# Writing out the loops over pairs of steps in a two-layer Mamba-2 kernel

## The edit

`walk` no longer emits a loop. Each engine's program holds the slots from -8 to the last one after another, 138 in all, and every wait compares with a constant. A slot no longer carries a loop counter. The work of a slot, its order and its waits are as before.

```diff
         class Slot:
-            def __init__(self, q0, steps):
+            def __init__(self, q0):
                 self.k = q0 % SLOTS
-                self.s = q0 // SLOTS + steps
+                self.s = q0 // SLOTS
...
-        LOOP_FROM = 2
-
-        def walk(eng, slot):
-            for q in range(-SLOTS, LOOP_FROM):
-                slot(Slot(q, 0))
-            for b in range(B):
-                first = b * G * SLOTS + LOOP_FROM
-                with eng.Fori(0, G // 2 - 1) as i:
-                    for d in range(2 * SLOTS):
-                        slot(Slot(first + d, 2 * i))
-                for q in range(first + (G - 2) * SLOTS, first + G * SLOTS):
-                    slot(Slot(q, 0))
+        def walk(slot):
+            for q in range(-SLOTS, NSLOT + 2):
+                slot(Slot(q))
...
         def par_loads(sl, d):
-            return 16 * ((sl.q0 // SLOTS + d) // 2 + 1) + 8 * sl.steps
+            return 16 * ((sl.s + d) // 2 + 1)
...
-            walk(pe, slot)
-            feed_forward(Slot(END, 0), None, turn, multiply)
+            walk(slot)
+            feed_forward(Slot(END), None, turn, multiply)
```

More of the change, by code:

```diff
@@ L190, in build @@
         class Slot:
-            def __init__(self, q0, steps):
+            def __init__(self, q0):
                 self.k = q0 % SLOTS
-                self.s = q0 // SLOTS + steps
+                self.s = q0 // SLOTS
                 self.b = min(max(q0 // SLOTS, 0) // G, B - 1)
                 self.par = (q0 // SLOTS) % 2
-                self.q0, self.steps = q0, steps
+                self.q0 = q0
                 self.prev = 1 <= q0 <= NSLOT
@@ L205, in at @@
             def at(self, d):
-                return Slot(self.q0 + d, self.steps)
+                return Slot(self.q0 + d)
             def n(self, per_slot=1):
@@ L386, in slot @@
                     sp.dma_start(sign_raw, sign_d.rearrange("(k p) o -> p k o", p=P)).then_inc(sign_ld, 16)
-            walk(sp, slot)
+            walk(slot)
             for n in range(B * U):
@@ L603, in split_w @@
                     act.activation(whi[:, j % RING], wraw[:, j % RING], ACT.Copy).then_inc(w_hi, 1)
-            split_w(Slot(-SLOTS, 0), Slot(-SLOTS, 0).tiles())
+            split_w(Slot(-SLOTS), Slot(-SLOTS).tiles())
             input_hi(0)
@@ L743, in conv_tile @@
                 return xs[p][:, j] if j < XT else bc[p][:, j - XT]
-            walk(act, slot)
-            feed_forward(Slot(END, 0), None, turn, None)
+            walk(slot)
+            feed_forward(Slot(END), None, turn, None)
         @block.gpsimd
@@ L770, in _ @@
             norm_root(0)
-            split_w(Slot(-SLOTS, 0))
+            split_w(Slot(-SLOTS))
             masked = pool.to_reg(MASKED)
@@ L843, in ffn_norm_root @@
                 pool.tensor_tensor(nrs[:, u], nrs[:, u], mhalf[:, 0:1], ALU.pow).then_inc(ffn_root, 1)
-            walk(pool, slot)
+            walk(slot)
         @block.vector
@@ L1118, in slot @@
                     mean_square(sl.at(-1))
-            walk(dve, slot)
-            feed_forward(Slot(END, 0), None, turn, add_ffn)
+            walk(slot)
+            feed_forward(Slot(END), None, turn, add_ffn)
 def kernel(L0_attn_hidden_states, L0_attn_in_proj_w, L0_attn_conv_w, L0_attn_conv_b, L0_attn_dt_bias, L0_attn_D,
```

## The computation

```python
def _L0_attn_ref(hidden_states, in_proj_w, conv_w, conv_b, dt_bias, D, norm_w, out_proj_w):
    proj = hidden_states @ in_proj_w.T
    gate, xBC, dt = jnp.split(proj, [INTER, INTER + CONV_DIM], axis=-1)
    ...                       # causal conv of 4 taps over time, then silu
    x, Bm, Cm = jnp.split(xBC, [INTER, INTER + NG * SS], axis=-1)
    y = _ssd(x.reshape(...), Bm.reshape(...), Cm.reshape(...), D, dt, dt_bias)   # chunked scan, 4 chunks of 128
    yg = y.reshape(Bsz, S, INTER) * jax.nn.silu(gate)
    ...                       # each of 8 groups divided by its root mean square
    return out @ out_proj_w.T

x = x + _L0_attn_ref(_layernorm(x), ...)          # x is 2 x 512 x 512
x = x + einsum(_layernorm(x), sign) * softplus(scale)
```

## Baseline

| | |
|---|---|
| time, median of 3 (range) | 1697.96 us (1695.5 to 1698.32) |
| profiled execution, its span | 1701.98 us, 1700.2 us |
| instructions in the profile | 32046 |
| busy: TensorE matmul, VectorE, ScalarE, GpSimd | 96%, 83%, 69%, 60% |
| chain that ended last, by kind | PE 78%, DVE 7%, ACT 6%, issue 5%, POOL 2%, DMA 1% |
| DMA queues marked instruction | 89 and 93 packets, 1.46 and 0.76 MB |

### Profiler output for the unedited kernel

One profiled execution on the slowest core, in us unless ns is written; L12 is line 12 of the kernel. 1 busy time (PEld: TensorE's weight loads), 2 busy tenths in 40 slices (PEclk: granted clock), 3 DMA queues, 4 the chain that ended last, 5 costly groups with the idle time before them and its releaser, 6 DMA issues.

```text
span 1700.2 us, 32046 instructions
## 1 busy us (share of the span) xinstructions
PE 1626.4 (96%) x9812; PEld 1291.3 (76%) x9812; DVE 1410.4 (83%) x2055; ACT 1169.2 (69%) x2255; POOL 1027.1 (60%) x1039
## 2 busy tenths in 40 slices
PE   5989999999999999999999999999999999999888
PEld 4767878678777877777787877868777787877666
DVE  5769797887979889795978979788897979889696
ACT  3486867667676676767667686766868577686752
POOL 2357576566755676664766666566675666667452
PEclk9999999999999999999999999999999999999999
DMA  3563233334233342424333333333333333333221
GB/s 117 151 163 107 99 120 109 121 102 137 89 102 126 102 137 89 139 93 152 131 102 120 105 121 112 103 119 97 129 112 109 104 111 124 103 130 106 77 98 38
DMA packets 104710, 191.48 MB, mean 113 GB/s; under 512 B 28496, under 2 KB 31696, under 8 KB 104016
## 3 DMA queue, kind: packets, MB, share of 16 engines
q1 hardware_dynamic: 104528, 189.26, 34.8%
HBM read 183.45 MB, written 5.77 MB: 111 GB/s over the span
## 4 chain that ended last, share of the span: by engine, by line
PE 78%; DVE 7%; ACT 6%; issue 5%; POOL 2%; DMA 1%; SPq 0%; DVEq 0%; ACTq 0%; POOLq 0%
PE proj_ps L402 40%; PE out_ps L402 18%; PE y_ps L520 6%; PE y_ps L525 4%; PE st_ps L533 4%; PE xT_ps L498 3%; ACT seg L678 3%; DVE olo L1027 2%; DVE xs L973 1%; PE xT_ps L485 1%; DVE seg L1070 1%; PE misc_ps L505 1%; ACT ysq L659 1%; POOL sq L814 1%; ACT yhi L657 1%
## 5 line engine op out<-in xcount | busy, mean ns | idle before, releaser
L754 POOL TENSOR_TENSOR wlo<-wraw,whi 128x512 fp32r<-128x512 f32 x288 | 367.0, 1292 | 264.9 <-ACT whi L603 264.9
L402 PE MATMUL proj_ps<-hThi,whi 128*128 128x512 f32 x1152 | 465.3, 404 | 11.4 <-POOL wlo L754 4.6
L402 PE MATMUL proj_ps<-hThi,wlo 128*128 128x512 f32 x1152 | 453.3, 394 | 0.0
L402 PE MATMUL proj_ps<-hTlo,whi 128*128 128x512 f32 x1152 | 451.8, 392 | 0.0
L678 ACT ACTIVATE seg<-seg,dtcs 128x128 f32<-128x128 f32 x1024 | 313.2, 389 | 88.8 <-POOL seg L786 88.8
L814 POOL TENSOR_TENSOR sq<-ysq 128x256 f32<-128x256 f32 x128 | 114.4, 894 | 333.8 <-ACT ysq L659 333.8
L973 DVE SCALAR_TENSOR_TENSOR xs<-proj_ps,par,xs 128x511 f32<-128x511 f32 (+2 forms) x384 | 286.2, 746 | 18.9 <-ACT xs L629 9.8
L402 PEld LDWEIGHTS proj_ps<-hThi,whi 128*128 128x128 f32 x1152 | 218.4, 190 | 57.3 <-POOL wlo L754 6.7
L402 PEld LDWEIGHTS proj_ps<-hThi,wlo 128*128 128x128 f32 x1152 | 217.9, 189 | 48.1
L402 PEld LDWEIGHTS proj_ps<-hTlo,whi 128*128 128x128 f32 x1152 | 218.8, 190 | 42.7 <-issue 0.2
L402 PE MATMUL out_ps<-ohi,yhi 128*128 128x512 f32 x512 | 229.2, 448 | 0.5 <-DVE acc L1084 0.4
(11 more groups left out here) (149 smaller groups left out, 2831.3 us busy)
## 6 DMA issues: line engine op xcount, KB each, us to landing
wraw<-in_w SPq DMA_DIRECT2D x288, 256.0 KB, 3.0
csb<-cs_scratch SPq DMA_DIRECT2D x128, 512.0 KB, 4.2
oraw<-in_ow SPq DMA_DIRECT2D x128, 256.0 KB, 2.7
acc<-in_x SPq DMA_DIRECT2D x2, 1024.0 KB, 6.9
out<-acc SPq DMA_DIRECT2D x8, 256.0 KB, 2.0
hT_scratch<-ohi SPq DMA_DIRECT2D x1, 1024.0 KB, 5.3
hT_scratch<-olo SPq DMA_DIRECT2D x1, 1024.0 KB, 7.2
dtcs_scratch<-gate SPq DMA_DIRECT2D x16, 64.0 KB, 3.6
```

The source lines that it names most:

```text
L402: last = pe.matmul(out, a(kt), m(kt), start=start and kt == 0 and i == 0, stop=stop and kt == n_k - 1 and i == 2)
L754: pool.tensor_tensor(wlo[:, j % RING], wraw[:, j % RING], whi[:, j % RING].bitcast(F32), ALU.subtract).then_inc(w_lo, 1)
```

## Measured

The kernel needs nearly the same time, 0.45% less.

The written-out kernel takes 1689.68 us (median of 7 runs, 1688.73 to 1692.95), the kernel before 1697.09 us beside it (7 runs, 1692.57 to 1701.54). The ratio is 0.9955, with a 95% interval of 0.9939 to 0.9971: faster by about 0.45%, 7.4 us, where 19.5 us were forecast. The profiled executions are 1701.98 us before and 1690.6 us after, 11.4 us apart; the one before is 0.4 us longer than the longest of the seven runs of its kernel.

A forecast was written before the change was run, and what follows sets the result against it. TensorE was taken to bound most of each step, except the first three slots, held up by VectorE and ScalarE. 1697.96 us less 19.5 us for four jumps, nothing for the rest, gave 1678.5 us, 8 times in 10 between 1674 and 1684.

The forecast's parts named there:

- Where the jumps lie and what they cost: Four jumps back to a loop's head, on the path that sets the end: 5.54, 4.98, 5.36 and 3.58 us, 19.5 in all.
- Waits on registers cost nothing on the path: In the loops' slots, replacing register waits with constant ones should bring nothing on the path.
- Written-out slots take what looped ones without a jump take: Slots outside the loops already show the looped pace, 98.20 us a step without a jump, so writing out adds nothing.
- The stretch taken as proof: After the second loop's end, written-out slots take 36.03 us from the first state product to the next in the chain.
- The second proof: Steps 7 and 8, nearly all written out, take 196.18 us for two, read as no price for written-out slots.
- That the straight program would be fetched in pieces with gaps: Strongest way to a slower end: 4.9 us in each of 12 looped steps, about 1737 us; slower by over 0.2%: 0.02.

## Review

### Why the prediction was wrong

The forecast was 1678.5 us: 1697.96 us less 19.5 us for four jumps back to a loop's head, and nothing for the rest. Measured were 1689.68 us, above the range, with the direction right.

**Where the jumps lie and what they cost: right in kind, the price that of one long execution.** The kernel's 16 steps are alike, and four of them held a jump. The steps that lost a jump now take 98.8 us instead of 101.8 to 103.7 us. With the loops kept and only the jump announced ahead of time, the kernel took 1682.27 us against 1699.97 us, 17.7 us less. The forecast took the price from one execution, which was slower (1701.98 us) than the median that it was set off against (1697.96 us). Part of that price was TensorE's clock: in three of the four steps with a jump the granted clock was 0.98, and the jump cost 4.9 to 5.5 us; in the fourth it was 1.00, and the jump cost 3.5 us. In the profiled execution of the looped kernel with its table load made late, the clock fell in two of the four, and they cost 15.7 us together. The 13 runs of the kernel before fit this: the longest, 1704.22 us, had the lowest granted clock, 0.985, and the shortest, 1692.94 us, the highest, 0.991.

**Waits on registers cost nothing on the path: nearly right.** Written out, with the table load early, a step takes 98.14 us, against 98.21 to 98.24 us in the loop, so they and all else that the loop adds to a step without a jump cost about 0.1 us.

**Written-out slots take what looped ones without a jump take: wrong, and this is the step that failed.** They took 98.81 us a step instead of 98.22 us. The main cause of the small gain is that in the written-out code ScalarE's table load for the gates' silu, once at the end of each step, stands behind the wait for VectorE's last gate copy, where in the loop it ran ahead of that wait. It starts 0.89 us late, and its 1.28 us then lie on the path at the end of every step. With nothing changed in the written-out kernel but the order of the two waits, it took 1679.57 us: about 10 us came back. That this lies only 1.1 us above the forecast is in part luck: the new order also puts the load early at the four ends of steps that were written out in the kernel before, a gain that the forecast did not have (the step that ends at the first of them after a loop takes 98.14 us instead of 98.98 us). With the same swap made to the looped kernel, which puts its load late, that kernel grew by 0.4%, to 1706.15 us.

The profiled executions add up so. Of the 16 ends of steps 12 had been looped (96 of the 128 slots lie in the loops, and 32, not 36, are written out). The four steps with a jump fell by 16.9 us: 19.3 us for the jumps, less the late load at their ends, 0.6 us each. The six others between two looped ends rose by 3.5 us, and the rest of the execution, which holds the other two looped ends, by 2.0 us; together 11.4 us less. The medians differ by 7.4 us, with an interval of 4.9 to 10.4 us from the ratio: the kernel before is also the one whose time scatters, by 9 us, while the written-out one scatters by 4 us.

The step failed by where it was read. The stretch taken as proof, 36 us of step 14 after the last loop's end, holds the start of a step, but not its end, where the silu of the gates stands. The second proof, 196.18 us for steps 7 and 8 together, is a sum of two unlike steps: by the matmuls of the first state product, step 7 takes 97.28 us, and step 8, whose gates come from a silu in written-out code, 98.90 us, 0.7 us more than a looped step. Step 7 follows the reload of hThi and hTlo and takes 97.26 to 97.28 us in all five kernels, wherever the table load stands. Its shortness has another cause, and it hid the price in step 8. The profile before had the answer in two more places. Its waits over the whole execution (engine, line, waited for: us in total, times, longest) hold this line for the silu of the gates:

```profile
ACT L651 <- DVE gate L984: 4.6, 4, 1.9
```

It waits 4 times for 16 steps, and 4 is the number of written-out ends. In the kernel after it waits every time:

```profile
ACT L642 <- DVE gate L975: 15.3, 16, 1.9
```

And the gates' silu at the last written-out end, step 14's, starts 98.98 us after the one before it, where looped ones without a jump are 98.2 us apart. That is a sign and not a price, as it runs from an early silu to a late one.

**That the straight program would be fetched in pieces with gaps: it did not happen.** The longest gap of that kind at the scan's weight loads is 0.4 us in the written-out kernel, and with the table load early its steps take 98.14 us.

### What to carry to other kernels

When a stretch of a profile is taken to price another form of the same code, it must hold the whole period, with the boundary where the serial work sits; count how often each wait occurs, and ask why it is 4 and not 16. Where waits on constants stand ahead of a function that needs a new table, put the one that ends late first, and see in the emitted program that the table load does not stand behind it; with waits on registers the right order was the other one. When a stall is priced from one execution, read the granted clock just behind it too: here part of the price came and went with it. A loop can pay for each jump back on several engines at once, and announcing the jump can recover that without writing the loop out.

### What the runs showed of the hardware

A taken jump back over 16 slots of code left ScalarE idle for 4.6 us and TensorE's weight loads for 2.7 us at one jump of the kernel before. By the profiles of two executions its price over a common step was 3.0 to 3.5 us where TensorE's granted clock stayed at 1.00 and 4.3 to 5.5 us where it fell to the lower level just behind the jump. Announced at the head of the loop body, the same jump left a step at 98.29 to 98.32 us, 0.1 us over a looped step of the kernel before. The Trainium skill, in the page "Runtime: NRT & Kernel Launch", section "Instruction fetch mechanics", says that a taken branch to code outside the window at hand has to fetch the target before execution goes on. The trace agrees with a stall at the jump; its size here is the 3.0 to 3.5 us. Announcing also lowered the traffic of one of the two code queues, from 93 packets to 61, about that of the written-out kernel (63).

A table load took 1.283 us at every one of the 16 silus of the gates, the figure of the Trainium skill's page "ScalarE: Activation LUTs", section "What ACT_TABLE_LOAD costs". The same section of the Trainium skill adds about 1.38 us of drain to a switch. Here the load started 0.01 us after the instruction before it had ended, and the silu 1.30 us after the load had started, so this case shows no such drain, and the measurement decides. What the switch costs on the path depended here on where the wait stood: a step was 0.6 to 0.7 us shorter where the load ran while the operand was awaited than where it stood behind that wait.
